# Making a norm's factors inside the next stage, in two parts, instead of between two stages

**Profile.** How to read it: one execution, slowest core, us unless ns; L and a number is a source line. 1 busy time by engine, 2 the same in 40 slices (tenths; PEclk the granted TensorE clock), 3 DMA queues, 4 the chain that set the end, 5 groups by cost and what they waited for, 6 DMA issues and landing times. The chain is left out here.

```text
span 4182.9 us, 81949 instructions
## 1 busy us (share of the span) xinstructions
PE 3608.3 (86%) x29573; PEld 2923.5 (70%) x29573; DVE 2885.2 (69%) x4362; ACT 2480.9 (59%) x3697; POOL 2214.9 (53%) x1177
## 2 busy tenths in 40 slices
PE   6996999999999699999599999767878768877887
PEld 3555888888888588888355555467777756666666
DVE  7886777777777466666788888689999952222222
ACT  6884777777777355555366666567777742222222
POOL 1114666666666355555488888678898920000000
PEclk9998999999999899999799999889999989998999
DMA  7875999999997899999599999679999999999998
GB/s 256 271 263 186 288 315 287 315 288 314 288 314 228 323 376 384 390 387 349 214 358 356 358 357 355 226 241 337 341 337 335 338 339 404 406 407 406 406 407 334
DMA packets 968763, 1367.89 MB, mean 327 GB/s; under 512 B 26234, under 2 KB 818228, under 8 KB 965172
## 3 DMA queue, kind: packets, MB, share of 16 engines
q1 hardware_dynamic: 968628, 1366.02, 92.9%
HBM read 834.48 MB, written 531.44 MB: 327 GB/s over the span
## 5 line engine op out<-in xcount | busy, mean ns | idle before, releaser
L652 PE MATMUL zset<-const_rows,rt 128*128 128x256 f16 x2304 | 628.5, 273 | 32.3 <-DMA rt<-norm_rows 32.3
L1464 PE MATMUL sqbank<-kap,half_ones 128*128 128x128 f16 x2304 | 511.3, 222 | 160.7 <-DVE sq_stage L1539 119.4
L654 PE MATMUL zset<-wh,pj_yh 128*128 128x256 f16 x2304 | 628.6, 273 | 0.0
L655 PE MATMUL zset<-wl,pj_yh 128*128 128x256 f16 x2304 | 628.5, 273 | 0.0
L656 PE MATMUL zset<-wh,pj_yl 128*128 128x256 f16 x2304 | 628.5, 273 | 0.0
L926 DVE SCALAR_TENSOR_TENSOR mix_o<-mix_bank,mix_res 128x384 f32<-128x384 f32 x384 | 206.7, 556 | 560.9 <-PE mix_bank L832 399.5
L703 DVE SCALAR_TENSOR_TENSOR zset<-zset,pj_sig 128x512 f32<-128x512 f32 x576 | 401.8, 699 | 276.5 <-ACT pj_sig L678 276.5
L911 ACT ACTIVATE mix_res<-mix_res,mix_st 128x1152 f32<-128x1152 f32 x128 | 173.1, 1352 | 552.4 <-DMA mix_res<-x 552.2
L631 POOL TENSOR_TENSOR pj_yl<-x_rows,pj_yh 128x512 f16<-128x512 f32 x288 | 332.8, 1156 | 314.6 <-ACT pj_yh L666 314.6
L860 POOL TENSOR_TENSOR mix_S<-mix_S,mix_sq 128x1152 f32<-128x1152 f32 x128 | 340.2, 2658 | 278.3 <-ACT mix_sq L847 278.3
L678 ACT ACTIVATE pj_sig<-zset 128x512 f32<-128x512 f32 x576 | 342.7, 597 | 216.9 <-PE zset L656 178.6
(11 more groups left out here) (255 smaller groups left out, 11183.6 us busy)
## 6 DMA issues: line engine op xcount, KB each, us to landing
x_rows<-in_x SPq DMA_DIRECT2D x24, 3072.0 KB, 14.6
r_rows<-r_full SPq DMA_DIRECT2D x96, 768.0 KB, 14.0
a_parts<-pj_stage_a SPq DMA_DIRECT2D x72, 1024.0 KB, 5.3
b_parts<-pj_stage_b SPq DMA_DIRECT2D x72, 1024.0 KB, 9.1
mix_pb<-b_parts SPq DMA_DIRECT2D x64, 1152.0 KB, 10.4
ab_sum<-mix_o SPq DMA_DIRECT2D x128, 576.0 KB, 8.3
mix_pa<-a_parts SPq DMA_DIRECT2D x64, 1152.0 KB, 12.5
parts_first<-in_x SPq DMA_DIRECT2D x96, 768.0 KB
```

The costliest lines, as they stand in the source:

```text
L652: pe.matmul(dst, lhsT=rt[k][:, t0 // QT, kt * 128:(kt + 1) * 128], rhs=p.const_rows[:, u, w], start=True, stop=False)
L654: pe.matmul(dst, lhsT=hi, rhs=p.wh[:, w], start=False, stop=False)
L655: pe.matmul(dst, lhsT=hi, rhs=p.wl[:, w], start=False, stop=False)
L1464: pe.matmul(dst, lhsT=p.half_ones[:, :], rhs=p.kap1[:, int(r), :], start=True, stop=False)
```

**Timings so far.**

| what | value |
|---|---|
| median of three executions | 4194.2 us (4191.96 to 4196.43) |
| the profiled execution's own time | 4184.63 us |
| its span in the trace | 4182.9 us |
| busy PE, DVE, ACT, POOL | 3608.3, 2885.2, 2480.9, 2214.9 us |
| mean DMA rate over the span | 327 GB/s |

**Task.**

```python
proj = xn @ W_proj
a1, a2, b1, b2 = jnp.split(proj, 4, axis=-1)
g = jax.nn.sigmoid(xn @ W_gate)
a = jax.nn.sigmoid(a1) * a2
b = jax.nn.sigmoid(b1) * b2
ab = jnp.einsum('bikc,bjkc->bijc', a, b)
out = _layernorm(ab, ln2_g, ln2_b) @ W_ab      # second norm: its factors are what this change moves
return g * out
```

**Patch.**

`mix0_` now ends after its sums. S1, S2 and the squares' tiles outlive it, the six `rows` buffers are allocated and zeroed at its beginning, and at its end SyncE loads the three factor rows of the first norm for the first six tiles (they now are rows 0 to 2, and the second norm's are 3 to 7). In `join0` the factors of the second norm are made in two parts: part 0 is one third of S1 and S2 (image rows 0 to 127, 384 columns), its 14 steps placed before and between the first six `norm` pieces; part 1 is the other two thirds (768 columns), four steps of it before those pieces, and the other ten one each behind the first ten pairs of gates. Each part has its own five stores, the second after the first six tiles' stores and loads, and SyncE waits for them. `spread_first` reads three partitions only, and TensorE computes the second gate argument before its first `spread_second`.

```diff
-            halves = sb("halves", [128, 2, 2, ROW], F16)
...
-                    sp.wait_ge(halves_ready, 1)
-                    for row, (q, half) in enumerate(((0, 0), (0, 1), (1, 0), (1, 1), (1, 0))):
-                        sp.dma_start(p.norm_rows[row].rearrange("(t p) k -> p t k", p=128),
-                                     halves[:, q, half, :].rearrange("p (t k) -> p t k", t=KT)).then_inc(rows_stored, 16)
-                    sp.wait_ge(rows_stored, 16 * 5)
+                    for k in range(len(p.join_rows)):
+                        sp.wait_ge(p.join_rows_zeroed, k + 1)
+                        load_join_first(sp, p, k)
...
-                    act.wait_ge(var_ready, 1)
-                    act.activation(sq[0][:, :], sq[1][:, :], ACT.Sqrt).then_inc(root_ready, 1)
...
+                    for k in range(len(p.join_rows)):
+                        dve.memset(p.join_rows[k][:, :, :], 0.0).then_inc(p.join_rows_zeroed, 1)
...
-                    dve.wait_ge(s2_added, C + 2)
-                    step(dve.tensor_scalar(S1[:, :], S1[:, :], 1.0 / C, None, ALU.mult))
-                    step(dve.tensor_tensor(S1[:, :], S1[:, :], S1[:, :], ALU.mult))
-                    step(dve.scalar_tensor_tensor(out=sq[1][:, :], in0=S2[:, :], scalar=1.0 / C, in1=S1[:, :],
-                                                  op0=ALU.mult, op1=ALU.subtract))
-                    dve.tensor_scalar(sq[1][:, :], sq[1][:, :], 0.0, EPS, ALU.max, ALU.add).then_inc(var_ready, 1)
-                    dve.wait_ge(root_ready, 1)
-                    step(dve.reciprocal(S2[:, :], sq[0][:, :]))
-                    refined_rsqrt(dve, step, S2[:, :], sq[1][:, :], S1[:, :])
-                    step(dve.tensor_tensor(S1[:, :], S2[:, :], sq[1][:, :], ALU.mult))
-                    for q, whole in enumerate((S2, S1)):
-                        step(dve.tensor_copy(halves[:, q, 0, :], whole[:, :]))
-                        step(dve.tensor_tensor(halves[:, q, 1, :], whole[:, :], halves[:, q, 0, :], ALU.subtract))
-                    dve.sem_inc(halves_ready, 1)
...
+def load_join_first(engine, p, t):
+
+    rows = p.join_rows[t].shape[1]
+    engine.dma_start(p.join_rows[t][0:3, :, :], p.norm_rows[0:3, t * rows:(t + 1) * rows, :]).then_inc(p.join_loaded[t], 16)
...
+        halves = sb("r2_halves", [128, 2, 2, p.KT * N], F16)
+        PARTS = (slice(0, N), slice(N, p.KT * N))
...
+                src_of = lambda q, half, part: halves[:, q, half, PARTS[part]].rearrange("p (t k) -> p t k", k=N)
+                rows_of_part = (slice(0, 128), slice(128, N))
+
+                def store_second(part):
+                    sp.wait_ge(halves_ready, part + 1)
+                    for row, (q, half) in enumerate(((0, 0), (0, 1), (1, 0), (1, 1), (1, 0))):
+                        sp.dma_start(p.norm_rows[3 + row, rows_of_part[part], :].rearrange("(t p) k -> p t k", p=128),
+                                     src_of(q, half, part)).then_inc(rows_stored, 16)
+                    sp.wait_ge(rows_stored, (part + 1) * 16 * 5)
+                store_second(0)
                 for k in range(RING):
-                    sp.wait_ge(rows_zeroed, k + 1)
-                    load_rows(k, k)
+                    sp.dma_start(rows[k][3:8, :, :], p.norm_rows[3:8, k * ROWS:(k + 1) * ROWS, :]
+                                 ).then_inc(second_loaded[k], 16)
...
+                body(0, True)
+                store_second(1)
+                with sp.Fori(1, BODIES - 1) as i:
...
-                        last = pe.matmul(psr[:, r, 0:N], lhsT=p.s_rows[:, :], rhs=rows[k][:, 2 * u + r, :],
+                        last = pe.matmul(psr[:, r, 0:N], lhsT=p.s_rows[0:3, :], rhs=rows[k][0:3, 2 * u + r, :],
...
+                    if u == 0 and isinstance(i, int) and i == 0:
+                        pe.wait_ge(second_loaded[k], 16)
...
                 gate_argument(0, 0, 0)
-                spread_second(0, 0, 0)
                 spread_first(0, AHEAD // PAIRS, AHEAD % PAIRS)
                 gate_argument(0, 0, 1)
+                spread_second(0, 0, 0)
...
+                for part, at in enumerate(PARTS):
+                    act.wait_ge(var_ready, part + 1)
+                    act.activation(sq[0][:, at], sq[1][:, at], ACT.Sqrt).then_inc(root_ready, 1)
...
-                for k in range(RING):
-                    dve.memset(rows[k][:, :, :], 0.0).then_inc(rows_zeroed, 1)
...
+                def factor_step(part, j):
+
+                    var, root, r, other = (t[:, PARTS[part]] for t in (sq[1], sq[0], S2, S1))
+                    half = lambda q, h: halves[:, q, h, PARTS[part]]
+                    if j > 0:
+                        dve.wait_ge(r2_step[part], j)
+                    if j == 0:
+                        last = dve.tensor_scalar(other, other, 1.0 / C, None, ALU.mult)
+                    elif j == 1:
+                        last = dve.tensor_tensor(other, other, other, ALU.mult)
+                    elif j == 2:
+                        last = dve.scalar_tensor_tensor(out=var, in0=r, scalar=1.0 / C, in1=other,
+                                                        op0=ALU.mult, op1=ALU.subtract)
+                    elif j == 3:
+                        last = dve.tensor_scalar(var, var, 0.0, EPS, ALU.max, ALU.add)
+                    elif j == 4:
+                        dve.wait_ge(root_ready, part + 1)
+                        last = dve.reciprocal(r, root)
+                    elif j == 5:
+                        last = dve.tensor_tensor(other, r, r, ALU.mult)
+                    elif j == 6:
+                        last = dve.tensor_tensor(other, other, var, ALU.mult)
+                    elif j == 7:
+                        last = dve.tensor_scalar(other, other, -0.5, 1.5, ALU.mult, ALU.add)
+                    elif j == 8:
+                        last = dve.tensor_tensor(r, r, other, ALU.mult)
+                    elif j == 9:
+                        last = dve.tensor_tensor(other, r, var, ALU.mult)
+                    elif j in (10, 12):
+                        last = dve.tensor_copy(half(j // 12, 0), r if j == 10 else other)
+                    elif j in (11, 13):
+                        last = dve.tensor_tensor(half(j // 13, 1), r if j == 11 else other, half(j // 13, 0), ALU.subtract)
+                    last.then_inc(r2_step[part], 1)
+                def factors_done(part):
+                    dve.wait_ge(r2_step[part], 14)
+                    dve.sem_inc(halves_ready, 1)
+
                 def step(i, k, t):
                     for u in range(PAIRS):
+                        n = k * PAIRS + u
                         scale_gate(i, k, u)
                         if exists(t, (u + AHEAD) // PAIRS):
                             norm(*pair_ahead(i, k, u, AHEAD))
                         times_gate(i, k, u)
+                        if isinstance(i, int) and i == 0 and n < 10:
+                            factor_step(1, 4 + n)
+                            if n == 9:
+                                factors_done(1)
+                for j in range(4):
+                    factor_step(0, j)
+                for j in range(4):
+
+                    if j == 1:
+                        dve.wait_ge(r2_step[0], 4)
+                        dve.sem_inc(var_ready, 1)
+                    factor_step(1, j)
+                factor_step(0, 4)
+                dve.wait_ge(r2_step[1], 4)
+                dve.sem_inc(var_ready, 1)
                 for n in range(AHEAD):
+                    factor_step(0, 5 + n)
                     norm(0, n // PAIRS, n % PAIRS)
+                for j in range(5 + AHEAD, 14):
+                    factor_step(0, j)
+                factors_done(0)
```

More of the change, by code:

```diff
@@ L264, in _ @@
                 for row, half in enumerate((0, 1, 0)):
-                    sp.dma_start(p.norm_rows[5 + row].rearrange("(t p) k -> p t k", p=128),
+                    sp.dma_start(p.norm_rows[row].rearrange("(t p) k -> p t k", p=128),
                                  halves[:, half, :].rearrange("p (t k) -> p t k", t=KT)).then_inc(rows_stored, 16)
@@ L481, in _ @@
                 step(dve.memset(s3[:, :], 0.0))
-                for row in (5, 6):
+                for row in (0, 1):
                     step(dve.tensor_copy(s3[:, row:row + 1], p.st0[:, 0:1]))
-                step(dve.tensor_tensor(s3[:, 7:8], p.st0[:, 0:1], s3[:, 5:6], ALU.subtract))
+                step(dve.tensor_tensor(s3[:, 2:3], p.st0[:, 0:1], s3[:, 0:1], ALU.subtract))
                 dve.sem_inc(col_ready, 1)
@@ L521, in load_factor_rows @@
 def load_factor_rows(engine, p, row, k):
-    r1_of = p.norm_rows[5:8, :, :].rearrange("h (g m u) k -> u h g m k", m=IB // QT, u=QT)
+    r1_of = p.norm_rows[0:3, :, :].rearrange("h (g m u) k -> u h g m k", m=IB // QT, u=QT)
     for u in range(QT):
@@ L737, in mix @@
         if sums:
-            sq = [sb(f"sq{k}", [128, ROW], F32) for k in range(2)]
-            S1 = sb("S1", [128, ROW], F32)
-            S2 = sb("S2", [128, ROW], F32)
```

(31 more changed lines are left out.)

**Estimate beforehand.** The prediction took DMA transfers to set the joining stage's pace. It summed -10 us (earlier first gate), +9 (part 1 on VectorE) and +2 (stores) to about 0 to -2, forecasting 4193 us, range 4184 to 4201.

**Effect.** Change in run time: +0.47%.

| | before | after |
|---|---|---|
| median | 4194.2 us (4179.45 to 4197.65, 5 executions) | 4211.38 us (4206.78 to 4218.54, 5 executions) |
| span of the profiled execution | 4182.9 us | 4205.0 us |

The ratio is 1.0047 (95% interval 1.003 to 1.0064): the changed kernel is slower by 17 us, outside the forecast range of 4184 to 4201.

A forecast was written before the change was run, and what follows sets the result against it.

The forecast's parts named there:

- What bounds the stage: Joining stage: DMA is busy 0.97 of the time and TensorE waits for the rows' loads, so transfers set the pace.
- The lead: Start of the joining stage: first gate scaled at about 2035.5 us, 8.5 us gained, 10 with the second gate argument moved ahead.
- The first reciprocal: Part 0 of the second norm's factors on VectorE: at a third of the width it falls to about 2.5 us.
- Part 1 on VectorE: First ten pairs of the joining stage: ten added steps take 12 us, of which about 9 show as lost time.
- The second part's stores: Early joining stage: 0.7 MB at 356 GB/s in the full stream costs 2 us, with SyncE held behind them.
- The prediction's own sum: Whole kernel: -10 for the lead, +9 for part 1's steps, +2 for its stores, stated as about 0 to -2 us.
- The prediction's strongest rival: Joining stage: VectorE's gate-argument waits (37.6 us in 400) swallow most of part 1, lead kept, 4185 us; no separate chance given.

**Why the prediction was wrong.**

**The cause.** The change wins 10 us at the start of the joining stage. The work that it moves there takes nearly all of them back within eight tiles. Then the second part's five stores, with SyncE held at a wait until they have landed (the hold, below), make the transfers run dry and cost another 8 to 9 us. That is the main cause. (Tiles are numbered from 0, and a tile's time is the start of GpSimd's addition of x for it.) With the wait moved six tiles later the kernel ran at 1.0021 (1.0005 to 1.0036) of the time before, with it at 1.0047 and 1.0042 in two comparisons; the same five stores and wait added to the kernel before cost 1.0024 (1.0007 to 1.0041), 11 us by the medians. Every profile with the wait at its place has one idle time of 7.4 to 7.8 us on VectorE a few tiles later; with the wait moved the longest was 2.6 and 4.15 us. The rest of the loss is not settled: bringing the first norm's broadcast matmul back to 128 partitions, with the wait left in, gave 1.0009, and both together gave no more than moving the wait alone.

**What bounds the stage: right.** The prediction said that the joining stage goes at the pace of its transfers. DMA was busy 0.97 of the time in its middle before and after (356 and 354 GB/s in the 400 us from 2200 on), and a delay of 9 us taken between tiles 7 and 9 was not recovered: in the changed kernel tile 9 came 10.4 us after that of the kernel before, and tile 95 14.6 us.

**The lead: right.** The prediction counted on 8.5 us, and 10 with the second gate argument moved ahead, from a first scaled gate at 2035.5 us. It came at 2036.47 against 2044.00 before, though the stage ahead ended 2.5 us later, so the gain is 10.0 us counted from there. The first reciprocal took 2.54 us against an estimate of 2.5.

**Part 1 on VectorE: right in the mechanism, right or a little small in size.** Part 1 is the factors' work for image rows 128 to 383, ten of its steps placed behind the first ten pairs of gates. The prediction let about 9 us of the 12 us of these steps show by the tenth pair. Without these steps tile 7 was reached 10.1 us earlier than in the kernel before, with them 1.4 us later. Less the 2.5 us by which the changed kernel's run came late into the stage, the steps cost 9.0 us. Counted in the same way they cost 9.0 us in two more profiles with these steps and 11.6 and 12.1 us in the other two. The reciprocal alone took 4.95 us, between the gates of the first tile, and VectorE had stood idle for 6.38 us just ahead of the first gate; whether it would fit there was not tried.

**The second part's stores: this is the step that failed.** The prediction priced them at 2 us of transfer and named SyncE held behind them without giving that a number; they cost 8 to 9 us. Of the 2 us too, the size was low: five stores of 128 x 768 fp16 are 0.98 MB, not 0.7, or 2.8 us at 356 GB/s. The hold was the larger part. SyncE is the one queue that stores finished tiles and loads the tile six further on. Between 2092.31 and 2102.43 us it did neither: 4.16 us to issue five stores, 5.6 us for the wait on their landing. They were issued right behind 1.6 MB of loads, which I take to be why the wait was longer than the 1.3 us for the stores of the first part, rows 0 to 127. Tile 6 was finished 3.7 us into the hold, so its store and the loads for tile 12 went out 6.5 us late. An estimate from these numbers is 6.5 + 2.8, or 9.3 us. The ring of six looks like 39 us of cover at 6.5 us a tile, but VectorE's norm pieces run six pairs, three tiles, ahead of the gates. The load for tile n + 6 is issued when tile n is done, and its data is wanted three tiles later. In the kernel before, DMA was at 0.97 here; in the changed one it carried 328 GB/s instead of 360 from 2092 to 2122 us, VectorE stood for 7.53 us, and tile 9 came 9.0 us later relative to tile 7. With the wait moved that figure was 1.7 us and the rate 397 GB/s, and in a second kernel with the wait moved, where the first norm's matmul was also on 128 partitions, it was 5.8 us; with the hold alone in the kernel before it was 6.9 us.

The prediction's own sum, -10 + 9 + 2, is +1 and not the 0 to -2 that it states; the slip changes little, as its forecast of 4193 us would have been some 4195. With the stores at their measured cost it is -10 + 9 + 8 to 9, or +7 to +8, and in the trace the stage stood at +7.9 us at tile 9, counted from the end of the stage ahead. That is still less than the 17 us measured.

The prediction's strongest rival, that the waits for the gate argument swallow most of part 1 and the lead is kept, did not come about: part 1's steps took 9 us or more of the 10.

The wait itself can't go, only move. The Trainium skill, "DMA: Bandwidth & Descriptors", section "Two DMAs through the same engine are not ordered", says that a load which reads what an earlier store wrote needs a wait on that store's completion. Here the first load that reads part 1's rows is that of tile 32, twenty tiles after the first load behind the hold, so a wait anywhere up to there serves as well. No run here shows what happens without any wait.

**The three-partition matmul: missed altogether.** The prediction passed over the change from 128 to 3 partitions in the first norm's broadcast. In the trace the two matmuls of this broadcast start 0.43 us after the two ahead of them, and the next matmul starts 0.42 us after that; with 128 partitions both steps are 0.32 to 0.33 us. Timeline of TensorE's weight loads (PEld) and matmuls in the changed kernel:

```profile
2312.54 0.49 PE L1095 MATMUL psq<-join_rows,pick 128*128 128x384 f16 x2
2312.96 0.11 PEld L1069 LDWEIGHTS psr<-join_rows,s_rows 3*128 3x128 f16 x2 [0.32 <-DVE join_yn L1225]
2312.97 0.49 PE L1069 MATMUL psr<-join_rows,s_rows 3*128 3x384 f16 x2
2313.39 0.10 PEld L1082 LDWEIGHTS psz<-join_yh,gh 128*128 128x128 f16 x1 [0.32 <-issue]
2313.39 0.34 PE L1082 MATMUL psz<-join_yh,gh 128*128 128x384 f16 x1
```

and in the run with 128 partitions from the seventh tile on:

```profile
2302.41 0.49 PE L1096 MATMUL psq<-join_rows,pick 128*128 128x384 f16 x2
2302.57 0.26 PEld L1070 LDWEIGHTS psr<-join_rows,s_rows 128*128 128x128 f16 x2
2302.73 0.49 PE L1070 MATMUL psr<-join_rows,s_rows 128*128 128x384 f16 x2
2302.89 0.10 PEld L1083 LDWEIGHTS psz<-join_yh,gh 128*128 128x128 f16 x1
2303.06 0.33 PE L1083 MATMUL psz<-join_yh,gh 128*128 128x384 f16 x1
```

With 3 partitions the next weight load starts together with its matmul, 2313.39 both; with 128 it starts 0.17 us ahead, 2302.89 against 2303.06. That makes 0.2 us in this sequence, 0.13 us for each pair of image rows on average (7.6 us more of busy time in 200 us with 60 pairs), and TensorE busy 0.96 instead of 0.92 of the stage. Whether this adds to the time is not settled. With the 128 partitions back and the hold left in, the kernel ran at 1.0009 (0.9994 to 1.0024), clear of the changed kernel's 1.0047 and 1.0042; with the hold gone as well, at 1.0016 (1.0002 to 1.0029) against 1.0021 with the hold gone alone, no difference. One reading is that a TensorE with more slack wins back part of what the hold lost: from tile 9 to the last the delay fell by 2.8 us with 128 partitions and grew by 4.2 us with 3. The other traces do not bear it out. The changed kernel measured again grew by 1.3 us, and the kernel before with the hold added, which has 128 partitions, by 3.5 us. Why the changed kernel with 128 partitions and the hold ran quicker than with the hold gone is open.

**What stays open.** Counted from the end of the stage ahead, the joining stage accounts for 12.1 us of the 22.1 us between the two profiled spans, and for 11.0 us in the second profile of the changed kernel. 2.5 us lie ahead of it, which a kernel with an untouched first product exceeds (5.1 us). The stages behind it took 7.5 and 4.6 us longer in the two profiles of the changed kernel, in code that the change leaves as it was, and 1.1 us longer in the kernel before with the hold added. Part of these differences is the choice of execution: the profiled one of the kernel before lay 9.6 us below its median, that of the changed kernel 4.6 us below its own. With the wait moved the stage itself was only 4.0 us longer in the trace, while the medians lie 12 us apart. No run here tells what the rest is.

**What to carry to other kernels.**

When a queue both stores finished tiles and loads new ones, price a wait on it by how long it keeps the next load from being issued, issue time included, and compare that with the distance to the first use of the data, not with the depth of the ring. Place such a wait later, ahead of the first instruction that needs it; the runs here moved it by six tiles, and no further. Work moved from a gap into a stage that is already at its bound is paid in the stage: the gap's gain has to be larger than the work less the stage's idle time.

**What the runs showed of the hardware beyond that.**

A matmul on 3 partitions between matmuls on 128 was not cheaper than one on 128: its two neighbours' starts moved apart from 0.32 to 0.43 us, since weight loads on either side of it no longer ran ahead. The Trainium skill, "TensorE: Matmul & The Clock Gate", section "Step-by-step: what each phase is for", says that weight loads are pulled ahead of running matmuls when their row groups don't conflict or when they go to the background buffer, and that the count of rows does not matter to a load's time. The loads' own time agrees (0.09 us each with 3 rows, 0.10 us with 128), but with the row counts mixed they were not pulled ahead, so the count mattered for the sequence.

A stall can cost more than its own length. After the 5.89 us in which TensorE waited for tile 12's rows its granted clock was 0.50 from 2112.10 to 2116.60 us, the lower of its two levels (1.2 instead of 2.4 GHz), and a fp16 matmul of 384 columns took 0.52 us instead of 0.33. My estimate from these numbers is some 2 us of lost matmul time, half of the 4.5.

A completion wait took 1.3 us for five stores of part 0 in an idle stretch and 5.6 us for five stores of twice the size behind a tile's loads.

VectorE's step of 128 x 384, 0.55 us as a rule, took 2.07 us where it started 0.7 us into a subtraction on GpSimd of 2.36 us, and ended 0.4 us after it:

```profile
2020.16 2.36 POOL L1188 TENSOR_TENSOR join_yl<-join_yn,join_yh 128x1152 f16<-128x1152 f32 x1 [21.46 <-ACT join_yh L1149]
2020.87 2.07 DVE L1267 TENSOR_TENSOR mix_S<-mix_S 128x384 f32<-128x384 f32 x1
```
